# Attention values with v stationary, and probabilities divided before they are turned

## What was changed

The value products have v as the stationary operand and the turned probabilities as the moving one, so that `b_pv` holds the output already turned: head i of a pair in partitions 64i to 64i+63, queries along the columns. The null product becomes four of 128 columns. The division by the row sums is done on the probabilities, one step after the exponential: the pair's first head on VectorE, the second on ScalarE in batches 0, 1, 6 and 7 and on GpSimd in the others. All that follows the probabilities is one step later. The division of the bank and the four transposes are gone; VectorE copies `b_pv` to `oT`. The low parts of the expert tiles (`xf_l`) come directly behind the maxima on VectorE, and GpSimd's gathers for the batches from 2 on are spread over steps.

```diff
# GpSimd
+            def shares(s):
+                for k in [k for k in step_at(s, 1) if not shared_on_act(k)]:
+                    qt, hp = divmod(k % STEPS, HP)
+                    n, h = NULL + P * (qt + 1), 2 * hp + 1
+                    pool.wait_ge(dve_rl, k + 1)
+                    pool.wait_ge(act_exp, 2 * k + 2)
+                    mine = prb[k % 3][:, 1, 0:n]
+                    nc.gpsimd.tensor_tensor(mine, mine, rl[:, qt, h:h + 1].to_broadcast([P, n]), ALU.mult).then_inc(pool_share, 1)
# ScalarE
+            def shares(s):
+                for k in [k for k in step_at(s, 1) if shared_on_act(k)]:
...
+                    nc.scalar.activation(prb[k % 3][:, 1, 0:n], prb[k % 3][:, 1, 0:n], ACT.Copy, scale=rl[:, qt, h:h + 1]).then_inc(act_share, 1)
# VectorE
-                for m in quad_at(s, 7):
...
-                    nc.vector.tensor_tensor(o_half[m % 2].rearrange("p (h d) -> p h d", h=HALF), b_pv.rearrange("p (h d) -> p h d", h=HALF),
-                                            heads8.unsqueeze(2).to_broadcast([P, HALF, DH1]), ALU.mult).then_inc(dve_norm, 1)
+                for m in quad_at(s, 8):
+
                     dve.wait_ge(pe_pvn, m + 1)
+                    if m:
+                        dve.wait_ge(pe_op, m)
+                    nc.vector.tensor_copy(oT[:].rearrange("p a q -> p (a q)"), b_pv).then_inc(dve_oT, 1)
...
+            def heads(s):
+                for k in step_at(s, 1):
...
+                    dve.wait_ge(act_exp, 2 * k + 2)
+                    nc.vector.reciprocal(rl[:, qt, h:h + 2], lsum[:, qt, h:h + 2]).then_inc(dve_rl, 1)
+                    dve.wait_ge(dve_rl, k + 1)
+                    mine = prb[k % 3][:, 0, 0:n]
+                    nc.vector.tensor_scalar(mine, mine, rl[:, qt, h:h + 1], None, ALU.mult).then_inc(dve_share, 1)
...
-            all_steps(scores, tile_parts, turned_outputs, rows, route1, last_rows, front, late_mixing)
+            all_steps(scores, tile_low, heads, tile_parts, rows, route1, last_rows, front, late_mixing)
# TensorE
             def values(s):
-                for k in step_at(s, 3):
+                for k in step_at(s, 4):
...
-                    for i in range(2):
-                        h = 2 * (p % HP) + i
-                        at = (k % 4 * 2 + i) * DH1
-                        for c in range(p // HP + 1):
-                            ins = nc.tensor.matmul(b_pv[:, at:at + DH1], prT[k % 3][:, i, c * P:(c + 1) * P], v[:, c, h * DH1:(h + 1) * DH1],
-                                                   start=(k % 4 == 0 and i == 0 and c == 0), stop=False, skip_group_check=True)
+                    at = k % 4 * P
+                    for c in range(p // HP + 1):
+                        for i in range(2):
+                            h = 2 * (p % HP) + i
+                            ins = nc.tensor.matmul(b_pv[i * DH1:(i + 1) * DH1, at:at + P], v[:, c, h * DH1:(h + 1) * DH1],
+                                                   prT[k % 3][:, i, c * P:(c + 1) * P], start=(k % 4 == 0 and c == 0), stop=False,
+                                                   skip_group_check=True)
...
-                    nc.tensor.matmul(b_pv, pnT[:], nvbd[:, m % 2], start=False, stop=True, skip_group_check=True).then_inc(pe_pvn, 1)
+                    for a in range(4):
+                        ins = nc.tensor.matmul(b_pv[:, a * P:(a + 1) * P], nvbd[:, m % 2, a * P:(a + 1) * P], pnT[:], start=False, stop=(a == 3),
+                                               skip_group_check=True)
+                    ins.then_inc(pe_pvn, 1)
...
-                    for i in range(4):
-                        ins = nc.tensor.transpose(b_y[:, i * P:(i + 1) * P], o_half[m % 2][:, i * P:(i + 1) * P], ident)
-                    ins.then_inc(pe_oT, 1)
...
             def turned_values(s):
-                for k in step_at(s, 1):
+                for k in step_at(s, 2):
...
-                    pe.wait_ge(act_exp, 2 * k + 2)
+                    pe.wait_ge(dve_share, k + 1)
+                    wait_shares(pe, k)
```

More of the change, by code:

```diff
@@ L159, in build @@
         qsT = [qs_all[:, i * S:(i + 1) * S] for i in range(RING)]
-        o_half = [qs_all[:, i * 512:(i + 1) * 512] for i in range(2)]
         mix = [sb(f"mix{i}", [P, D]) for i in range(2)]
@@ L297, in build @@
         pool_root, unit = sem("pool_root"), sem("unit")
[L299 to L302, removed]
+        pe_sim, pe_prT, pe_pv, pe_pnT, pe_pvn, pe_op = (
+            sem(f"pe_{n}") for n in ("sim", "prT", "pv", "pnT", "pvn", "op"))
+        dve_sim, dve_null, dve_pnh, dve_pnT, dve_rl, dve_share, dve_oT, dve_add = (
+            sem(f"dve_{n}") for n in ("sim", "null", "pnh", "pnT", "rl", "share", "oT", "add"))
+        act_share, pool_share = sem("act_share"), sem("pool_share")
         act_exp, act_prT = sem("act_exp"), sem("act_prT")
@@ L363, in build, with shared_on_act, wait_shares @@
         ON_DVE = (0,)
+        SHARE_ON_ACT = (0, 1, 6, 7)
+        def shared_on_act(k):
+            return k // STEPS in SHARE_ON_ACT
+        def wait_shares(engine, k):
+            if shared_on_act(k):
+                engine.wait_ge(act_share, sum(shared_on_act(i) for i in range(k + 1)))
+            else:
+                engine.wait_ge(pool_share, sum(not shared_on_act(i) for i in range(k + 1)))
         FIRST = lambda n: [f"max{n}", f"hit{n}", f"named{n}", f"least{n}", f"pick{n}"]
@@ L526, in _, with take_rows @@
             nc.gpsimd.tensor_tensor(nvbd[low], raw_nv[low], nvbd[low].bitcast(F32), ALU.subtract).then_inc(nv_set, 1)
-            def take_rows(b):
+            def take_rows(b, parts=range(2 * T)):
                 if b == 0:
@@ L535, in take_rows @@
                     pool.wait_ge(x1_set, b - 1)
[L536 to L540, removed]
+                for n in parts:
+                    t, k = divmod(n, 2)
+                    nc.gpsimd.indirect_dma_start(out=taken_rows[b % 2][:, t, k], out_offset=None, in_=expert_rows,
+                                                 in_offset=bass.IndirectOffsetOnAxis(ap=pos[0][:, k, T * b + t:T * b + t + 1], axis=0))\
+                        .then_inc(rows_taken[b % 2], 16)
             def row_roots(g):
@@ L583, in rows @@
                     row_roots(1)
-                if s % 3 == 0 and 0 <= s < 3 * (B - 2):
-                    take_rows(s // 3 + 2)
+                for b in range(2, B):
+                    parts = [n for n in range(2 * T) if s == 3 * (b - 2) + 2 * n // 3]
+                    if parts:
+                        take_rows(b, parts)
                 if s == 8:
@@ L624, in take_tiles @@
                                 .then_inc(rows_taken[b % 2], 16)
-            all_steps(rows, tile_rows, take_tiles, front)
+            all_steps(shares, rows, tile_rows, take_tiles, front)
         @block.scalar
@@ L869, in scores @@
                                              bias=mneg[:, qt, h:h + 1], accum_out=lsum[:, qt, h:h + 1]).then_inc(act_exp, 1)
+            def shares(s):
+                for k in [k for k in step_at(s, 1) if shared_on_act(k)]:
+                    qt, hp = divmod(k % STEPS, HP)
+                    n, h = NULL + P * (qt + 1), 2 * hp + 1
+                    act.wait_ge(dve_rl, k + 1)
+                    act.wait_ge(act_exp, 2 * k + 2)
+                    nc.scalar.activation(prb[k % 3][:, 1, 0:n], prb[k % 3][:, 1, 0:n], ACT.Copy, scale=rl[:, qt, h:h + 1]).then_inc(act_share, 1)
             def values(s):
-                for k in step_at(s, 1):
+                for k in step_at(s, 2):
                     n = P * (k % STEPS // HP + 1)
@@ L878, in values @@
                                          ACT.Copy).then_inc(act_prT, 1)
-            all_steps(tile_parts, scores, router_inputs, route1, front, values, attention_rows, late_mixing)
+            all_steps(tile_parts, scores, shares, router_inputs, route1, front, values, attention_rows, late_mixing)
         @block.vector
@@ L1357, in front, with tile_low @@
                         unit_vectors(nc.vector, m % 8)
-            def tile_parts(s):
+            def tile_low(s):
                 for i in tile_at(s, 1):
@@ L1364, in tile_parts @@
                         .then_inc(tile_dve["xl"], 1)
+            def tile_parts(s):
                 for i in tile_at(s, 2):
@@ L1390, in scores @@
             def scores(s):
-                for m in quad_at(s, 7):
[L1393 to L1397, removed]
+                for m in quad_at(s, 8):
                     dve.wait_ge(pe_pvn, m + 1)
-                    if m >= 2:
-                        dve.wait_ge(pe_oT, m - 1)
-                    nc.vector.tensor_tensor(o_half[m % 2].rearrange("p (h d) -> p h d", h=HALF), b_pv.rearrange("p (h d) -> p h d", h=HALF),
-                                            heads8.unsqueeze(2).to_broadcast([P, HALF, DH1]), ALU.mult).then_inc(dve_norm, 1)
+                    if m:
+                        dve.wait_ge(pe_op, m)
```

(34 more changed lines are left out.)

## The computation

```python
k = jnp.concatenate([nk, k], axis=2)
v = jnp.concatenate([nv, v], axis=2)
q = _l2norm(q) * q_scale
k = _l2norm(k) * k_scale
sim = jnp.einsum('bhid,bhjd->bhij', q, k) * ATTN_SCALE
sim = sim + dist[None, None] * slopes[None, :, None, None]
sim = jnp.where(causal_mask[None, None], neg, sim)
attn = jax.nn.softmax(sim, axis=-1)
out = jnp.einsum('bhij,bhjd->bhid', attn, v)
out = out.transpose(0, 2, 1, 3).reshape(b, n, HEADS * DIM_HEAD)
return out @ w_out
```

## Baseline

| | before |
|---|---|
| median of 3 runs | 651.79 us (651.78 to 653.04) |
| the profiled execution | 651.31 us, span 649.4 us |
| PE / PEld busy | 570.0 us (88%) / 452.0 us (70%) |
| DVE / ACT / POOL busy | 422.6 us (65%) / 430.5 us (66%) / 356.6 us (55%) |
| mean granted TensorE clock | 0.984 |

### Its profile

The page is one execution under the profiler, slowest core; times in us unless marked ns, Lnnn a source line. Parts: engine busy times, 40 slices in busy tenths (PEclk is TensorE's granted clock), DMA queues, the critical chain, the costliest instruction groups (busy, mean ns, idle before and its releaser), DMA issues.

```text
span 649.4 us, 13422 instructions
## 1 busy us (share of the span) xinstructions
PE 570.0 (88%) x3792; PEld 452.0 (70%) x3792; DVE 422.6 (65%) x1523; ACT 430.5 (66%) x1197; POOL 356.6 (55%) x310
## 2 busy tenths in 40 slices
PE   2447899986889989889999999999999999998797
PEld 1445689774668767667777778778777787786576
DVE  5784855466887866888656565565466565677653
ACT  2724786444868778675677776777776776886452
POOL 3617874236888696345464643554555442788820
PEclk9999999997999999999999999999999999999889
DMA  8602233410111021000000000111001100121200
GB/s 307 215 4 58 66 95 74 152 44 6 37 26 34 2 76 56 2 1 3 12 17 27 24 22 22 30 29 22 18 25 30 21 14 14 27 57 53 54 9 10
DMA packets 26326, 29.13 MB, mean 45 GB/s; under 512 B 3920, under 2 KB 22384, under 8 KB 25744
## 3 DMA queue, kind: packets, MB, share of 16 engines
q1 hardware_dynamic: 21680, 18.89, 9.1%
q0 software_dynamic: 4576, 9.38, 6.3%
HBM read 19.94 MB, written 8.32 MB: 44 GB/s over the span
## 4 chain that ended last, share of the span: by engine, by line
PE 58%; DVE 15%; POOL 14%; issue 8%; ACT 2%; DMA 1%; SPq 0%; DVEq 0%; POOLq 0%; ACTq 0%
PE b_last L1816 8%; PE b_upB L1801 7%; PE b_rest L1865 4%; PE b_upB L1787 4%; POOL taken L622 4%; POOL moe_buf L499 4%; PE b_last L1679 3%; POOL rn L571 3%; PE b_rest L1654 3%; PE b_upA L1734 2%; PE b_upA L1472 2%; PE b_rest L1836 2%; PE b_last L1472 2%; PE b_rest L1613 2%; PE b_upA L1473 2%
## 5 line engine op out<-in xcount | busy, mean ns | idle before, releaser
L868 ACT ACTIVATE prb<-prb,mneg 128x130 f32<-128x130 f32 (+1 forms) x256 | 114.7, 449 | 100.3 <-DVE mneg L1415 99.5
L571 POOL TENSOR_TENSOR rn<-ss,halves 128x8 f32<-128x8 f32 x64 | 107.0, 1672 | 101.3 <-DVE ss L1353 100.6
L1415 DVE CUSTOM_DVE_ANT_0 prb<-b_upB,bias 128x130 f32<-128x130 f32 (+1 forms) x256 | 81.7, 356 | 118.0 <-PE b_upB L1801 117.2
L499 POOL DMA_INDIRECT moe_buf<-normal_rows,source x79 | 79.5, 1006 | 95.8 <-PE b_rest L1768 63.7
L1816 PEld LDWEIGHTS b_last<-v,prT_all 128*128 128x128 f32 x768 | 100.8, 193 | 12.6 <-DVE qs_all L1401 5.6
L1816 PE MATMUL b_last<-v,prT_all 128*128 128x64 f32 x768 | 102.0, 269 | 3.0 <-DVE qs_all L1401 3.0
L1801 PE MATMUL b_upB<-qkT 64*128 64x258 f32 (+1 forms) x512 | 78.7, 384 | 0.4 <-DVE pnT L1425 0.4
L877 ACT ACTIVATE prT_all<-b_rest 128x512 f32<-128x512 f32 (+1 forms) x128 | 61.3, 479 | 7.7 <-PE b_rest L1865 7.2
L1865 PE MATMUL b_rest<-cst,prb 128*128 128x128 f32 x384 | 64.2, 277 | 0.0
L314 POOL TENSOR_TENSOR qk<-qk,rn 128x512 f32<-128x512 f32 x56 | 59.1, 1055 | 4.4
L1865 PEld LDWEIGHTS b_rest<-cst,prb 128*128 128x128 f32 x384 | 48.2, 151 | 17.1 <-issue 16.7
(11 more groups left out here) (325 smaller groups left out, 1296.2 us busy)
## 6 DMA issues: line engine op xcount, KB each, us to landing
expert_rows<-moe_buf SPq DMA_DIRECT2D x20, 128.0 KB
expert_rows<-moe_buf SPq DMA_DIRECT2D x39, 64.0 KB
bias<-w_up SPq DMA_DIRECT2D x1, 2048.0 KB, 9.2
down<-w_dn SPq DMA_DIRECT2D x2, 1024.0 KB, 10.0
moe_buf<-w_up SPq DMA_DIRECT2D x4, 512.0 KB, 4.0
moe_buf<-normal_rows,source POOLq DMA_INDIRECT x79, 2.6
qk<-x SPq DMA_DIRECT2D x8, 128.0 KB, 3.9
v<-w_qk SPq DMA_DIRECT2D x1, 1024.0 KB, 11.7
```

The source lines that it names most:

```text
L499: nc.gpsimd.indirect_dma_start(out=room, out_offset=None, in_=normal_rows[layer], in_offset=bass.IndirectOffsetOnAxis(ap=source[layer][:, ...
L571: nc.gpsimd.tensor_tensor(rn[hs], ss[hs], halves[:], ALU.pow).then_inc(pool_root, 1)
L868: nc.scalar.activation(prb[k % 3][:, i, 0:n], prb[k % 3][:, i, 0:n], ACT.Exp, scale=-1.0, bias=mneg[:, qt, h:h + 1], accum_out=lsum[:, qt, ...
L1415: nc.vector.tensor_tensor_reduce(prb[k % 3][:, i, 0:n], b_sim[i][:, 0:n], bias[:, h, KEYS - n:KEYS], 1.0, FMAX, ALU.add, ALU.min, mneg[:, ...
```

## Measured

The kernel now needs 1.4% more time.

The changed kernel takes 661.48 us (median of 9 runs, 658.45 to 663.85), the kernel before 651.79 us (10 runs); the ratio is 1.0141, 95% interval 1.0117 to 1.0164. The profiled execution took 660.05 us, with a span of 658.2 us.

The account below looks back on a forecast made before the run. TensorE was taken to bound the kernel, busy 39.68 of 40 us; its terms 15 + 9 - 6 - 6 gave 12 us saved, with some 2 us for added delay, about 10 us at the end: 641 us, range 624 to 656.

Parts of the forecast that it names:

- TensorE's sum: TensorE's total time, taken to decide the result: 15 + 9 - 6 - 6 = 12 us less.
- The value products of a step with two chunks of keys: Eight passes on TensorE, 0.84 us before, forecast at about 0.70: 0.14 us saved in 64 steps, 9 us.
- Those of a one-chunk step: Value products on TensorE in one-chunk steps: about 0.1 us lost in each of 64, 6 us.
- that 6 us term: Four null products instead of one on TensorE: perhaps 0.2 us lost in each of 32 groups, 6 us.
- the forecast's 15 us for the output transposes: Removing the four transposes of the divided output saves TensorE about 0.48 us in each of 32 groups, 15 us.
- The 2 us for the added step of delay: One more step of delay was forecast to cost some 2 us at the end.
- VectorE and GpSimd have room: The added division passes on VectorE and GpSimd were taken to fit in their idle time; no size in the sum.
- The other side: Heads not side by side, or turns waiting for GpSimd or ScalarE, 0.2 us in 128 steps: about 660 us; slower 0.18.
- The doubling of the columns: Value products' moving side has 128 columns instead of 64, which would double the streaming unless the heads run side by side.
- ScalarE's limit: In batch 6 ScalarE goes from 32.4 to about 37.8 of 40 us, so the gain there is nearly cut off.

## Afterwards

### Why the prediction was wrong

The measured 661.5 us lie beyond the forecast of 641 us and its range of 624 to 656.

The main cause is the division ahead of the turn: it cost 28 us, against some 18 us that the rest of the change, the new products above all, saved. With the division left out and the new products kept the kernel took 633.3 us; with the division kept and the old products put back it took 679.1 us. Before and after are 651.8 and 661.5 us, so in the total each part is worth about the same with or without the other (27 and 28 us; 18.5 and 17.6 us). The figures against the kernel before also hold what changed besides, such as its own division of the bank and one step less of delay; no run takes these apart.

- **TensorE's sum was forecast as 12 us less. Its sign and mechanism held; its size was some 6 us low.** The value products of a step with two chunks of keys were taken as 0.14 us cheaper: they hold TensorE 0.59 instead of 0.84 us, less some 0.08 us of shape change ahead (from whole-array products to products of 64 output partitions), so 0.17. Those of a one-chunk step were taken as 0.1 us dearer: 0.37 us against 0.38 before, with the same 0.08 ahead, so about 0.07. The four null products, taken as 0.2 us dearer in a group, hold 0.50 us, and the single one 0.50 as well (454.53 to 455.03 in the trace of before), so that 6 us term was nearly nothing. With the forecast's 15 us for the output transposes the sum is 64 x 0.17 + 15 - 64 x 0.07 = 21 us; the runs show about 18. The 2 us for the added step of delay no run separates.
- **The step that failed is "VectorE and GpSimd have room".** That was the forecast's reason to give the added VectorE passes no term in its sum; it rested on the busy share (VectorE 28.10, GpSimd 26.08 of 40 us). Room on average says nothing of what stands behind a pass in an engine's order. In a step with an expert tile, VectorE now did the reciprocal (0.15 us) and the division (0.53 us, or 0.82 with two chunks, beside GpSimd's) before the tile's hidden values, and the next tile's first product waits for those: 7.5 us in 12 waits between 332 and 540 us, where the kernel before shows 1.1 and the kernel without any division 1.0. With the hidden values moved ahead of the division, and of the small copies and additions that share its place in VectorE's order, the kernel took 650.4 us, and nearly all of the gain lies in batches 3 to 5 (206.1 to 195.8 us) where 35 of the 39 tiles are. So 10 of the 12 us that the division cost there (206.1 against 193.9 without it) went with the order. The wait depends on how soon TensorE comes to that product: with the old products and the same order it is 2.8 us.
- **The other side was named, but by a wrong way.** The prediction gave 660 us if the two heads did not run side by side or if the turns waited for the late division on GpSimd or ScalarE. The heads do run side by side: four more passes in a two-chunk step add 0.22 us (0.59 - 0.37), 0.055 each, where eight output-projection passes of the same 128 columns on the whole array held 0.99 us (459.69 to 460.68 in the trace of after), 0.124 each. The doubling of the columns, which the forecast feared, is small by itself: the old passes of 64 columns held 0.115 us each (four more took 0.84 - 0.38 = 0.46 us), against the 0.124 of 128. And TensorE stood idle ahead of the turns 0.7 us in the whole run, 0.4 of it for GpSimd. That the time came out near 660 us is a coincidence; it came from another wait.
- **The division's price on VectorE was not in the rows that were used.** The pass takes 0.29 us (one chunk) or 0.36 us (two) alone, but mostly 0.53 and 0.82 us when GpSimd divides at the same time, and up to 1.2 us beside GpSimd's multiply of the unit vectors where ScalarE divides all the second heads. With ScalarE dividing the second head throughout, the kernel took 653.9 us; with the second head's division left out, 650.2 us; with VectorE's multiply alone left out, 642.1 us. So two thirds of the 28 us hang on VectorE's multiply and what it delays.
- **ScalarE's limit fits.** In batches 6 and 7, where ScalarE was forecast to cut the gain off, the time is 119.6 us against 119.8 before; without any division it is 116.9. Which engine held it there no run shows.

What is only partly explained: batches 0 to 2, which have no expert tiles in this loop, lost 6.5 us against before and 12 against the kernel without division. Leaving out VectorE's multiply gave 8.7 of these 12 back, moving the hidden values nothing. TensorE's recorded waits in these batches sum to 16.6 us, against 9.3 without any division, 13.0 without VectorE's multiply and 14.4 before. The largest rises over the kernel without division are the waits for ScalarE's copies of the projections (8.2 against 4.0 us) and for VectorE's null copies (3.3 against 0.9).

Another part may be TensorE's clock. The changed kernel's stretches are these (busy us of PE, PEld, DVE, ACT, POOL, then clock):

```profile
161.00:180.00 19.00, 17.27 (x94) 11.00 (x93) 15.81 (x77) 16.58 (x55) 15.44 (x13) 0.81 0.13 35
180.00:330.00 150.00, 134.95 (x922) 90.19 (x922) 120.76 (x489) 112.12 (x314) 97.66 (x83) 0.97 0.08 22
```

These are the same stretches of the kernel before:

```profile
161.00:180.00 19.00, 16.96 (x107) 12.27 (x107) 16.01 (x75) 15.83 (x52) 16.14 (x15) 0.97 0.15 39
180.00:330.00 150.00, 137.04 (x977) 107.05 (x977) 114.86 (x439) 107.18 (x300) 94.59 (x73) 1.00 0.08 23
```

And this is the second stretch of the kernel without VectorE's multiply:

```profile
180.00:330.00 150.00, 139.44 (x1000) 92.84 (x997) 109.14 (x473) 120.67 (x340) 108.99 (x92) 1.00 0.08 23
```

The changed kernel has three stretches of 3.4 us at 1.2 GHz between 180 and 330 us (from 188.8, 229.7 and 270.7 us); the kernel without the multiply has none. An estimate from the clocks: the changed kernel lost at most 0.19 x 19 + 0.03 x 150 = 8 us to the lower level in these 169 us, the kernel before 0.6, the kernel without the multiply 4 (0.77 in the first stretch) and the one without any division 6 (0.68). So the clock may account for all of the 6.5 us lost against before, for 4 of the 8.7 that the multiply is worth here, but for only 2 of the 12 us against the kernel without division. No run holds the clock fixed, so its share stays open.

For the whole kernel the clock is not the division's price: its mean is 0.968 in the changed kernel, 0.970 without division (28 us faster) and 0.967 with the hidden values first (11 us faster), and between 340 and 540 us it is 1.00 in the kernel before, the changed one and both of these. But the mean of the kernel before is 0.984, so what the new products save is measured at a lower clock than the old ones had.

### What to carry to other kernels

When a pass is added to an engine with idle time, ask which instructions stand behind it in that engine's order and who waits for those; put the pass behind whatever feeds the engine that bounds the kernel. Here one swap in the order of VectorE's work was worth 11 us, more than half of the 18 us that the new layout saved without its division. And time a VectorE pass over SBUF with its neighbour on GpSimd running, as that can be twice its time alone (0.82 against 0.36 us here).

### What the runs showed of the hardware

VectorE's multiply and GpSimd's, both from SBUF to SBUF, do not share evenly: one of them is held up. The pair from the kernel with the hidden values first, where GpSimd is the slow one:

```profile
435.54 0.36 DVE L1455 TENSOR_SCALAR prb<-prb,rl 128x258 f32<-128x258 f32 x1
435.60 0.77 POOL L613 TENSOR_TENSOR prb<-prb,rl 128x258 f32<-128x258 f32 x1 [1.88 <-DVE rl L1452]
435.81 0.59 DVE L1487 COPY pn<-prb 128x12 f32<-128x12 f32 x1
```

and from the changed kernel, where VectorE is:

```profile
442.55 0.82 DVE L1455 TENSOR_SCALAR prb<-prb,rl 128x258 f32<-128x258 f32 x1
442.60 0.61 POOL L613 TENSOR_TENSOR prb<-prb,rl 128x258 f32<-128x258 f32 x1 [2.60 <-DVE rl L1452]
```

VectorE took its 0.36 us while GpSimd took 0.77, or 0.82 while GpSimd took 0.61, and in the second pair VectorE ended 0.16 us after GpSimd (443.37 against 443.21), as if most of its work came after the other's. The one that is not held up keeps its own time: with VectorE's multiply left out, GpSimd's pass of two chunks takes 0.62 us in the median. So the price is 0.46 us where VectorE is held up and 0.16 where GpSimd is. In the first pair VectorE paid as well, one instruction later: its null copy took 0.59 us instead of 0.16 and ended 0.03 us after GpSimd's pass. GpSimd was the one held up in 3 of the 32 two-chunk pairs of the changed kernel and in 11 of the 32 with the hidden values first. The Trainium skill, "SBUF — State Buffer", section "Who interferes with whom", says that a VectorE pass in a two-port mode and GpSimd hold the shared pair one at a time, and that issue order decides which blocks. The trace agrees that one holds the other up while it keeps its own time; which mode VectorE's pass ran in no run shows. By the recorded starts VectorE was first both times, by 0.06 and 0.05 us, so the records do not tell which of them had the pair.

Two value products with 64 output partitions each run side by side in the array, at 0.055 us for a pass of 128 columns (four more passes in a step add 0.22 us), where a pass of 128 columns on the whole array holds TensorE 0.124 us. A change from whole-array passes to these costs some 0.08 us ahead of them: the last projection pass of 512 columns then holds 0.32 us instead of 0.24. The Trainium skill, "TensorE: Matmul & The Clock Gate", section "Why this matters for your kernels", says that small outputs placed in different column groups run concurrently; the 0.055 against 0.124 us agrees.
